# Turning four more first-group probability tiles by VectorE and transfers, in a fused two-layer kernel

### What does this kernel compute?

```python
q = einsum('bsd,de->bse', hidden, wq).reshape(B, S, H, 192)
k, v = ...                      # from hidden @ wkv, 128 columns a head
scores = einsum('bqhd,bkhd->bhqk', q[..., :128], k) * 192 ** -0.5
probs  = softmax(where(causal, scores, -1e30), axis=-1)
attn   = einsum('bhqk,bkhd->bqhd', probs, v).reshape(B, S, H * 128)
out    = einsum('bse,ed->bsd', attn, wo)
# layer 1: x + attention(layernorm(x)) + moe(layernorm(x))
```

### What does the change do?

In `FIRST` pairs 1, 2, 4 and 5 go from `T`/`U` to `Z`/`H`; pair 3 stays `T`/`U`. The units of `FIRST` and `LAST` are put in another order. `LAST` keeps its kinds of units. Nothing else differs. The core of the diff:

```diff
 FIRST = listed("""
-    S0 X0 L0.5 R0 D0 D1 Z0
-    S1 P0.3 L0.3 X1 P1.1 R1 K2 P1.6 P1.2 Q0.1 L1.2
-    S2 H0 T1 X2 P1.7 O0 U1 R2 P1.4 O1
-    S3 T2 L1.4 U2 X3 E1 R3 P1.5 D2 D3 Q0.6 Q0.2
-    S4 L1.5 O2 T3 U3 X4 R4 M0.2 Q0.7 P1.3 O3
-    S5 E3 T4 U4 X5 P2.1 R5 L1.3 K3 P2.6 D4 O4
-    S6 T5 U5 X6 R6 Q0.4 P2.2 Z6 M0.4 D5 K4 O5
-    S7 E5 X7 L2.2 P2.7 R7 P2.4 L2.4 Z7 W1.0 P2.5
+    D0
+    S0 L0.5 X0 R0 D1 P0.3 Z0
+    S1 L0.3 P1.1 P1.6 X1 R1 P1.2 Z1
+    S2 X2 R2 L1.2 P1.7 H0 Q0.1 P1.4 Z2
+    S3 X3 R3 K2 L1.4 O0 H1 D2
+    S4 T3 O1 E1 H2 X4 P1.5 Q0.6 R4 D3 L1.5 O2 Z4 U3 Q0.2 P1.3 M0.2 Q0.7
+    S5 O3 E3 X5 R5 P2.1 Z5 L1.3 P2.6 H4
+    S6 X6 R6 D4 O4 P2.2 K3 Q0.4 K4 Z6 H5 M0.4 L2.2 P2.7 O5 E5
+    S7 X7 P2.4 L2.4 R7 P2.5 W1.0 D5 Z7
...
 LAST = listed("""
-    S0 L0.5 H-2 X0 R0 P0.3 D0 D1 W0.0 Z0 P1.1 L0.3 P1.6
-    S1 O-2 H-1 W0.1 X1 R1 Z1
-    S2 O-1 K2 E-1 P1.2 W0.2 W0.3 H0 L1.2 P1.7 X2 R2 Z2 P1.4
-    S3 D2 O0 W0.4 H1 L1.4 K3 X3 R3 W0.5 W0.6 Z3
-    S4 P1.5 L1.5 O1 H2 X4 Q0.1 R4 Z4 E1 P1.3 P2.1 D3
+    D0
+    S0 H-2 L0.5 X0 R0 P0.3 P1.1 D1 W0.0 Z0
+    S1 O-2 L0.3 H-1 W0.1 X1 R1 Z1 K2
+    S2 P1.6 P1.2 W0.2 L1.2 O-1 E-1 W0.3 H0 P1.7 X2 R2 Z2 W0.4 P1.4
+    S3 K3 O0 L1.4 H1 X3 R3 W0.5 Z3 W0.6 P1.5
+    S4 O1 E1 H2 L1.5 X4 R4 Q0.1 P1.3 D2 D3 P2.1 Z4
...
```

More of the change, by code:

```diff
@@ L84 @@
 FIRST = listed("""
-    S0 X0 L0.5 R0 D0 D1 Z0
-    S1 P0.3 L0.3 X1 P1.1 R1 K2 P1.6 P1.2 Q0.1 L1.2
-    S2 H0 T1 X2 P1.7 O0 U1 R2 P1.4 O1
-    S3 T2 L1.4 U2 X3 E1 R3 P1.5 D2 D3 Q0.6 Q0.2
-    S4 L1.5 O2 T3 U3 X4 R4 M0.2 Q0.7 P1.3 O3
-    S5 E3 T4 U4 X5 P2.1 R5 L1.3 K3 P2.6 D4 O4
-    S6 T5 U5 X6 R6 Q0.4 P2.2 Z6 M0.4 D5 K4 O5
-    S7 E5 X7 L2.2 P2.7 R7 P2.4 L2.4 Z7 W1.0 P2.5
[L93 to L100, removed]
+    D0
[7 more added lines that the diff above has]
+    S7 X7 P2.4 L2.4 R7 P2.5 W1.0 D5 Z7
+    S8 L2.5 H6 X8 W1.1 R8 W1.2 P2.3 Z8
+    S9 X9 L2.3 Q0.5 R9 Z9 M0.5 P3.1 O6 H7 Q0.3
+    S10 M0.3 Q1.1 K5 O7 E7 H8 X10 R10 Q1.6 Z10 Q1.2
+    S11 M1.2 P3.6 P3.2 O8 H9 L3.2 X11 P3.7 Q1.7 Q1.4 R11 P3.4 Z11 L3.4 M1.4 O9 W1.3 H10 W1.4
+    S12 E9 X12 Q1.5 R12 P3.5 M1.5 Z12
+    S13 X13 O10 L3.5 W1.5 R13 Q1.3 W1.6 M1.3 Z13 H11 P3.3 W1.7 P4.1 D6 L3.3 D7
+    S14 O11 H12 E11 X14 R14 P4.6 P4.2 Z14
+    S15 O12 H13 L4.2 X15 R15 P4.7 P4.4 L4.4 O13 Z15 E13 P4.5
 """)
@@ L120 @@
 LAST = listed("""
-    S0 L0.5 H-2 X0 R0 P0.3 D0 D1 W0.0 Z0 P1.1 L0.3 P1.6
-    S1 O-2 H-1 W0.1 X1 R1 Z1
-    S2 O-1 K2 E-1 P1.2 W0.2 W0.3 H0 L1.2 P1.7 X2 R2 Z2 P1.4
-    S3 D2 O0 W0.4 H1 L1.4 K3 X3 R3 W0.5 W0.6 Z3
-    S4 P1.5 L1.5 O1 H2 X4 Q0.1 R4 Z4 E1 P1.3 P2.1 D3
-    S5 W0.7 O2 H3 L1.3 X5 R5 Q0.6 Q0.2 Z5
[L127 to L136, removed]
+    D0
[4 more added lines that the diff above has]
+    S4 O1 E1 H2 L1.5 X4 R4 Q0.1 P1.3 D2 D3 P2.1 Z4
+    S5 W0.7 O2 H3 L1.3 X5 R5 Q0.6 Q0.2 Z5
+    S6 M0.2 X6 Q0.3 O3 H4 E3 R6 P2.6 M0.3 P2.2 Z6
+    S7 O4 L2.2 P2.7 H5 X7 R7 P2.4 Z7 Q1.1 L2.4 O5 Q1.6 E5
+    S8 H6 X8 Q1.2 R8 D4 P2.5 Z8 D5 O6 L2.5
+    S9 H7 X9 P2.3 R9 L2.3 P3.1 Z9 M1.2 Q1.3 P3.6 P3.2
+    S10 O7 M1.3 H8 L3.2 E7 X10 R10 P3.7 P3.4
+    S11 O8 H9 T10 L3.4 X11 R11 P3.5 O9 E9 U10 W1.0 W1.1 W1.2 O10
+    S12 T11 U11 X12 R12 L3.5 P3.3
+    S13 O11 E11 T12 U12 X13 R13 L3.3 W1.3 W1.4 O12
+    S14 T13 U13 W1.5 X14 O13 R14 W1.6 E13
+    S15 T14 U14 W1.7 X15 R15 O14 W2.0 W2.1 T15 U15 W2.2 O15 E15 W2.3 W2.4 W2.5 W2.6
 """)
```

### What does the profiler show before the change?

One profiled execution on the slowest core, in us unless ns is written; L12 is line 12 of the kernel. 1 busy time (PEld: TensorE's weight loads), 2 busy tenths in 40 slices (PEclk: granted clock), 3 DMA queues, 4 the chain that ended last, 5 costly groups with the idle time before them and its releaser, 6 DMA issues. The chain is left out here.

```text
span 1052.0 us, 19734 instructions
## 1 busy us (share of the span) xinstructions
PE 1046.5 (99%) x6025; PEld 918.3 (87%) x6025; DVE 804.3 (76%) x1959; ACT 541.8 (51%) x1573; POOL 753.8 (72%) x1030
## 2 busy tenths in 40 slices
PE   9999999999999999999999999999999999999998
PEld 8888878899898898888988898889888889888987
DVE  6588974467778787887788778877888787788775
ACT  4544320132665556556565556555656555555563
POOL 4787567897957884897498659847884897488821
PEclk9999999999999999999999999999999999999999
DMA  5111242210232443344344333433344244334322
GB/s 165 56 42 59 90 137 75 71 45 19 79 93 73 129 110 108 83 119 118 84 106 121 105 93 102 138 102 85 109 120 114 74 128 119 97 88 117 112 60 80
DMA packets 108120, 100.67 MB, mean 96 GB/s; under 512 B 72688, under 2 KB 88240, under 8 KB 107888
## 3 DMA queue, kind: packets, MB, share of 16 engines
q1 hardware_dynamic: 107728, 98.89, 33.5%
q10 hardware_dynamic: 288, 0.52, 0.1%
HBM read 74.26 MB, written 25.10 MB: 94 GB/s over the span
## 5 line engine op out<-in xcount | busy, mean ns | idle before, releaser
L1723 POOL TENSOR_TENSOR form_lo<-wqk_stage,form_hi 128x256 fp32r<-128x256 f32 x192 | 145.1, 756 | 16.0
L2068 ACT ACTIVATE prob<-prob,inv 128x128 f32<-128x128 f32 (+1 forms) x256 | 102.8, 449 | 87.0 <-DVE inv L2101 86.9
L2062 ACT ACTIVATE prob<-prob,top 128x128 f32<-128x128 f32 (+1 forms) x256 | 114.4, 450 | 46.2 <-DVE top L2095 45.5
L1777 POOL TENSOR_SCALAR vf_hi<-wvo_stage 128x512 fp32r<-128x512 f32 (+1 forms) x48 | 27.7, 577 | 112.8 <-DMA wvo_stage<-in_w_v 82.4
L197 PE MATMUL banks<-tT_hi,form_hi 128*128 128x512 f32 x256 | 101.5, 396 | 0.0
L198 PE MATMUL banks<-tT_lo,form_hi 128*128 128x512 f32 x256 | 100.5, 392 | 0.0
L199 PE MATMUL banks<-tT_hi,form_lo 128*128 128x512 f32 x256 | 100.2, 392 | 0.0
L2113 DVE TENSOR_TENSOR acc<-acc,banks 128x512 f32<-128x512 f32 x129 | 86.5, 673 | 15.3 <-PE banks L199 14.2
L2095 DVE CUSTOM_DVE_ANT_0 prob<-banks,mask 128x128 f32<-128x128 f32 (+1 forms) x256 | 80.8, 352 | 19.5 <-PE banks L2180 7.9
L197 PE MATMUL banks<-wo_hi,oT_hi 128*128 128x512 f32 x240 | 94.3, 393 | 0.0
L198 PE MATMUL banks<-wo_lo,oT_hi 128*128 128x512 f32 x240 | 94.0, 392 | 0.0
(11 more groups left out here) (358 smaller groups left out, 3643.3 us busy)
## 6 DMA issues: line engine op xcount, KB each, us to landing
bounce<-probT SPq DMA_DIRECT2D x117, 192.0 KB, 2.3
pT<-bounce SPq DMA_DIRECT2D x468, 48.0 KB, 1.9
wqk_stage<-in_w_qk SPq DMA_DIRECT2D x32, 512.0 KB, 4.2
wvo_stage<-in_w_v SPq DMA_DIRECT2D x34, 256.0 KB, 2.8
wvo_stage<-in_w_o SPq DMA_DIRECT2D x32, 256.0 KB, 2.8
wd_stage<-in_w_down SPq DMA_DIRECT2D x22, 256.0 KB, 2.7
gu_stage<-in_w_gu SPq DMA_DIRECT2D x10, 512.0 KB, 3.5
out<-acc SPq DMA_DIRECT2D x7, 256.0 KB, 2.0
```

Source lines behind the costliest of these rows:

```text
L1723: nc.gpsimd.tensor_tensor(form_lo[:, part], src[:, :], as_f32(form_hi[:, part]), ALU.subtract).then_inc(form_ready, 1)
L2062: ins = nc.scalar.activation(pr, pr, ACT.Exp, bias=top[:, n % 2, r:r + 1], scale=-1.0, accum_out=total[:, n % 2, r:r + 1])
L2068: ins = nc.scalar.activation(pr, pr, ACT.Copy, scale=inv[:, n % 2, r:r + 1])
```

### What were the times without the change?

| what | value |
|---|---|
| median of 3 runs | 1054.7 us (1053.23 to 1054.75) |
| profiled execution: its time, its span | 1054.01 us, 1052.0 us |
| TensorE (PE) busy | 1046.5 us, 99% |
| VectorE (DVE) busy | 804.3 us, 76% |
| GpSimd (POOL) busy | 753.8 us, 72% |
| ScalarE (ACT) busy | 541.8 us, 51% |
| granted TensorE clock | full throughout |
| attention's first scores | at about 264 us |

### What was predicted before the run?

TensorE was taken to bound the kernel, in group 0 too. Terms -1.3 - 0.3 + 2.3 gave +0.7 us, less 0.5 for gaps that may close: forecast 1054.8 us, range 1052.2 to 1057.2.

### What happened to the run time?

Run time went up by 0.51%.

| | before | changed |
|---|---|---|
| median | 1054.26 us (6 runs) | 1059.62 us (6 runs) |
| lowest, highest | 1053.23, 1054.75 us | 1056.92, 1061.21 us |
| span of the profiled execution | 1052.0 us | 1057.2 us |
| PE busy | 1046.5 us | 1046.2 us |
| DVE busy | 804.3 us | 809.9 us |

The changed kernel is slower: ratio 1.0051, 95% interval 1.0041 to 1.0062, or 5.4 us. It also scatters more, 4.3 us from lowest to highest against 1.5 us. The spans of its six executions average 1056.6 us; those of the 23 executions of the kernel before that were timed beside the experiments average 1051.8 us. So 4.7 us of the difference lie in the span, and the rest outside it.

The account below looks back on a forecast made before the run.

Parts of the forecast that it names:

- no change: Whole kernel: time stays within 0.2% of the kernel before, chance 0.68; faster by over 0.2% 0.17, slower 0.15.
- its 1.3 and 2.7 us ahead of the transposes: VectorE before T3: P1.4's combination and Z2 about 1.3 us, then pair 3's first instruction to end of normalisation 2.7 us.
- Transposes: TensorE, four pairs: three transposes and the slower start behind them go, 0.33 us a pair, 1.3 us back.
- A smoother start with a product between the first two scores: Start of group 0: a product between the first two scores may recover an estimated 0.3 us.
- The wait for pair 3's softmax at its transposes T3: Group 0 after S3: T3 can begin 4.1 us after S3, TensorE is there after 1.8 us; stall 2.3 us.
- The transfers lie off the path: Added VectorE transposes, 0.58 us each, and the transfers do not move the end, as VectorE is 76% busy.
- The rest of the rearrangement: Rearranged rest of both lists: may close gaps, 0.5 us taken off; more hidden gaps closed and small T3 stall give 1052.0 us.

### Why was the prediction wrong?

The forecast was 1054.8 us with a range of 1052.2 to 1057.2 and "no change" as the likely outcome. (Its terms give 0.2 us on top of 1054.7, so 1054.9, and its 1.3 and 2.7 us ahead of the transposes are 4.0 and not 4.1; neither slip matters.) The kernel took 1059.62 us, 5.4 us (0.5%) more than the 1054.26 us before.

In what follows S, T and O are the scores of a pair, its transposes by TensorE and its product with v, each with the number of the pair in the group; P and Q are products that make q and k, and v.

The main cause: in the changed first group TensorE waits about 5.7 us where it waited 0.7 us, and the twelve transposes that went give back only 1.3 us. The profiled pair of executions differs by 4.6 us from the first score of group 0 to that of group 2, and by 0.2 us the other way in all that follows; 5.0 us of new gaps in group 0 and 0.6 us in group 1, less the 1.3 us, make about 4.3 us of it. Of the gaps in group 0, 2.5 us stand between S3 and O1, 1.5 us at O4 and O5, and 1.4 us behind the load of head 2. How much of that the new order would cost by itself is not shown, since it was not run with TensorE still turning. The turning alone is no better: with the old order kept and the copies put where the old ones had stood, the kernel took 1069.9 us.

**Transposes, forecast 1.3 us back.** Right in size as far as can be read: four groups of three are gone at 0.33 us each, and the share of PE busy time hardly moves because overlap hides it.

**A smoother start with a product between the first two scores, forecast 0.3 us back.** It held. The first two scores took TensorE 1.47 us back to back (starts 263.33 to 264.80 us), where scores take 0.59 us a pair; in the new trace they take 0.58 and 0.57 us. A gap of 0.31 us ahead of the first product of probabilities and v is gone too.

**The wait for pair 3's softmax at its transposes T3, forecast 2.3 us.** 2.5 us came between S3 and O1, but only 0.13 us of them at T3 itself. The softmax of pair 3 ended 4.3 us after S3 began (275.54 to 279.86), where 4.1 were forecast. What the forecast did not see is a second limit of the same size: the next pair of scores, S4, is the first of head 1, and k of head 1 was evacuated only at 279.61 us. In the profile the blame lies on that one, because its wait comes first. That the size was met is in part luck. When the low part of k was computed first, the wait reappeared at the transposes, 1.3 us there, and the distance from S3 to O1 stayed at 4.7 us. When a product was moved in between, the loss went to O2, which waited 1.7 to 1.8 us for the evacuation of O1. None of three rearrangements there shortened the 13.0 us from S3 to S5 by more than 0.9 us.

**The transfers lie off the path: the first step that failed.** They do not: O4 and O5 wait 1.5 us (0.79, 0.56 and 0.18) for the parts of the turned tiles, because the copies stand behind other work on VectorE and ScalarE. In the old order it is far worse, since each engine goes through its list in order: ScalarE idled 3.6 us on one landing and held up the softmax behind it. The forecast had taken them as off the path because VectorE was busy only 76%; that share says nothing of when a tile is ready.

**The rest of the rearrangement, forecast as 0.5 us gained: the second step that failed.** It was not read at all. The load of head 2's weights was moved behind the transfers of pairs 1 and 2. It left at 280.7 instead of 271.6 us (8.3 us later if both are counted from the first score), and GpSimd, which the forecast does not mention, idled 6.25 us for it. The next load then waited in the queue for GpSimd, and the transfer of pair 6 waited behind that load for 3.4 us although its data were ready. In the profiled execution that cost TensorE 1.4 us in two waits, 0.41 us at a product of head 2 and 0.98 us at a product for v. With only this load put at the start of the group the kernel took 1057.4 us, ratio 1.0035 (1.0025 to 1.0045) against 1.0051 (1.0041 to 1.0062) for the changed kernel; the two intervals still meet. With the load put just ahead of pair 1 there was no gain, since the load then delayed that pair's transfer by 2.2 us. The cost varies: of three other kernels with the late load, the traces of two have neither wait, and the third, in which TensorE came to the place 0.9 us sooner, has 2.6 us. A wait of 0.58 us in group 1 is not part of it, since it also came with the load early and stayed away in those three. The Trainium skill, "DMA: Bandwidth & Descriptors", in the section "Anatomy of one DMA — SWDGE (gpsimd) path", says that the DMA engines do not wait on semaphores and that any such wait happens on the issuing sequencer before dispatch. The trace agrees for SyncE's queue: the load held it 4.31 us and the transfer behind it left only at 302.62 us.

**The clock: not in the forecast at all.** Every one of the 23 executions of the kernel before that were timed beside the experiments shows the full granted clock. Three of six of the changed kernel show a mean of 0.998; their spans average 1057.3 us, those of the others 1055.9. With the load at the start of the group it is four of eight, 1056.5 against 1055.1 us. The two groups of spans overlap (1055.2 to 1057.2 us against 1056.7 to 1058.2 us in the changed kernel), and the kept trace of the changed kernel is one with the full clock, so where its clock fell in the others is not seen. It is seen with the load put just ahead of pair 1: the granted clock is 0.79 in the stretch of 276 to 282 us and 0.92 in the next, right behind a gap of 2.4 us in TensorE's work, and matmuls start 0.42 us apart instead of 0.23. Up to 282.96 us the starts lose 1.6 us by this. So the waits cost themselves and, in about half of the executions, some 1.4 us more, which is an estimate from the averages above; that is about 0.7 us on average, and it may be part of why the changed kernel scatters over 4.3 us. The Trainium skill, "TensorE: Matmul & The Clock Gate", in the section "What's actually happening", has the throttled state as the default and activity as what releases it. These traces agree in that the clock fell only behind gaps.

What is left open: with room made about S4 (P1.5 ahead of it, the low part of k sooner) and the load at the start of the group the kernel still took 1058.3 us, and its trace has the waits for O1's evacuation (1.7 us), for S6 (0.5 us), for O4 and O5 (1.6 us) and two in group 1 (1.1 us). Whether any order of the first group lets the transfers win the 1.3 us was not tried. The landmarks of the last group's new order differ by 0.1 us from the old one, so it has no part in the result; it was not run by itself.

### What carries over to other kernels?

Where all engines follow one list, a changed list has to be read queue by queue: for every unit that moved, also loads, ask what it now stands behind and who waits for it, since one load moved by a few places cost 1.4 us in the profiled execution, as much as the transposes saved. Replacing a short operation on the critical engine by a longer path elsewhere needs the room of the whole path between producer and consumer, and the work that fills that room has to come from somewhere. Here the start of the attention, where there is little work to fill with, was a dear place for it. And when two producers of a wait end together, moving one shows nothing: list all that the next few instructions need before you price the move.

### What did the runs show of the hardware?

With the load just ahead of pair 1, a gap of 2.4 us in TensorE's work, just behind one of 0.8 us, was followed by a stretch at the lower clock that cost 1.6 us. The length of the longest single wait does not sort the kernels. The changed kernel and the one with the load at the start have two waits close together, of 0.8 and 1.6 us, and 7 of their 14 executions showed the lower clock. Two others have one of 1.7 or 1.8 us as their longest in group 0, and 1 of their 13 executions showed it.

A load of 512 KB issued 0.5 us ahead of a 192 KB transfer on the same queue put off the point at which the follow-up of that transfer could be issued from 2.0 to 4.2 us.
